# One 1250-row table half looked up, half gathered, in a recommender tower, and ids spread by full-height products

## The diff under test

The table of 1250 rows in position 1 of the lookup list (table 0) is looked up only for batch rows 256 to 511 (tiles 2 and 3); for tiles 0 and 1 it is a fourth table of the wide units. The one-hots of its group are 768 columns wide instead of 1024, its products 256 columns instead of 512, and there are 62 gathers instead of 60. The row buffers are seven of four instead of eight of three. The products that spread the ids over the partitions take 128 rows, of which 125 are zero, instead of 3; VectorE blanks them first. Two products with the identity between the spreading and the first lookup are left out.

```diff
+SHARED = 1
+GATHERED.insert(3, ONEHOT[SHARED])
-NWIDE = NGA % PER_DMA
+NWIDE = 4
-DMAS = NGA // PER_DMA
+DMAS = NGA // PER_DMA - 1
-UNIT_DMAS = 3
-ROW_BUFS = 8
+UNIT_DMAS = [NWIDE, NWIDE, NWIDE - 1, NWIDE - 1]
+ROW_BUFS = 7
...
-        ids_rows = sb("ids_rows", [SPREAD, B], i32)
-        ids_real = sb("ids_real", [SPREAD, B], f32r)
-        select = sb("select", [SPREAD, SPREAD, P], f32r)
+        ids_real = sb("ids_real", [P, B], f32r)
+        select = sb("select", [P, SPREAD, P], f32r)
+        ids_rows = ids_rep[0:SPREAD, ID_BUFS - 1, 0, :].bitcast(i32)
...
+        def columns(g):
+            return slice(HALF_B if SHARED in GROUPS[g] else 0, len(GROUPS[g]) * B)
+        def onehot_of(g, j):
+            return onehot[:, j % OH_BUFS].rearrange("p i b -> p (i b)")[:, columns(g)]
...
+            sp.wait_ge(ids_real_ready, 1)
             load_ids(2)
...
+                elif SHARED in GROUPS[g]:
+                    nc.scalar.activation(slot_of_all_rows(SHARED_SLOT, HALF_B, B), ps_lookup[g][:, 0, HALF_B:B], ACT.Copy)
+                    step = nc.scalar.activation(slot_of_all_rows(a + 1, 0, B), ps_lookup[g][:, 1], ACT.Copy)
...
-                    nc.vector.tensor_scalar(onehot[:, j % OH_BUFS, 0:n, :], ids, row_no[:, kind, c:c + 1], None,
+                    nc.vector.tensor_scalar(onehot_of(g, j), ids, row_no[:, kind, c:c + 1], None,
                                             ALU.is_equal).then_inc(onehot_ready, 1)
...
+            nc.vector.memset(ids_real[:, :].bitcast(f32), 0.0).then_inc(ids_blank, 1)
             dve.wait_ge(row_no_i_ready, 4)
...
-            nc.vector.tensor_copy(ids_real[:, :], ids_rows[:, :]).then_inc(ids_real_ready, 1)
+            dve.wait_ge(ids_blank, 1)
+            nc.vector.tensor_copy(ids_real[0:SPREAD, :], ids_rows[:, :]).then_inc(ids_real_ready, 1)
...
-                        matrix = onehot[0:k, (GROUP_START[g] + c) % OH_BUFS, j]
+                        b = slice(HALF_B if i == SHARED else 0, B)
+                        matrix, out = onehot[0:k, (GROUP_START[g] + c) % OH_BUFS, j, b], ps_lookup[g][:, j, b]
...
-            warm_up(4)
+            warm_up(2)
```

More of the change, by code:

```diff
@@ L55 @@
 GATHERED = [t for t in range(TABLES) if t not in ONEHOT]
+GATHERED.insert(3, ONEHOT[SHARED])
 NGA = len(GATHERED)
-NWIDE = NGA % PER_DMA
+NWIDE = 4
 LOOKUPS = ONEHOT
-LAST_SLOT = LAST[0]
-IN_SLOTS = ONEHOT[:LAST_SLOT] + [ONEHOT[pair[j]] for j in range(2) for pair in PAIRS_OF_LAST]
+LAST_SLOT = LAST[0] - 1
+IN_SLOTS = ONEHOT[:SHARED] + ONEHOT[SHARED + 1:LAST[0]] + [ONEHOT[pair[j]] for j in range(2) for pair in PAIRS_OF_LAST]
 SLOTS = [t + 1 for t in IN_SLOTS] + [0] + [t + 1 for t in GATHERED]
-DENSE_SLOT = NOH
-DMAS = NGA // PER_DMA
+DENSE_SLOT = NOH - 1
+DMAS = NGA // PER_DMA - 1
 TILE_DMAS = NWIDE + R * DMAS
@@ L67 @@
 GATHER_SLOT = WIDE_SLOT + NWIDE
-UNIT_DMAS = 3
-assert NWIDE == DMAS == UNIT_DMAS
-ROW_BUFS = 8
+SHARED_SLOT = WIDE_SLOT + NWIDE - 1
+UNIT_DMAS = [NWIDE, NWIDE, NWIDE - 1, NWIDE - 1]
+assert DMAS == NWIDE - 1
+ROW_BUFS = 7
 FP = 32
@@ L111 @@
 for tile in range(TILES):
-    UNITS.append((tile, None, 0, NWIDE))
+    UNITS.append((tile, None, 0, UNIT_DMAS[tile]))
     for r in range(R):
@@ L141, in tower @@
         index = sb("index", [P, TILES * TILE_DMAS], i32)
-        ids_rows = sb("ids_rows", [SPREAD, B], i32)
-        ids_real = sb("ids_real", [SPREAD, B], f32r)
-        select = sb("select", [SPREAD, SPREAD, P], f32r)
+        ids_real = sb("ids_real", [P, B], f32r)
+        select = sb("select", [P, SPREAD, P], f32r)
         ids_rep = sb("ids_rep", [P, ID_BUFS, 2, B])
+        ids_rows = ids_rep[0:SPREAD, ID_BUFS - 1, 0, :].bitcast(i32)
         dense_sb = sb("dense_sb", [P, TILES, D])
         dense_t = dense_sb.rearrange("d t (s q) -> d t s q", s=S)
-        rows = sb("rows", [P, ROW_BUFS, UNIT_DMAS, D])
+        rows = sb("rows", [P, ROW_BUFS, NWIDE, D])
         feat = sb("feat", [P, TILES, Q, S, FP])
@@ L169, in tower @@
         h2 = sb("h2", [P, M2, P])
-        y_sb = ids_rows[0:1, :].bitcast(f32)
+        y_sb = ids_rep[0:1, 0, 0, :]
         ps = ctx.enter_context(nc.psum_tensor("ps", [P, 8, BANK], f32))
@@ L198, in tower @@
         index_ready, dense_weights_ready = sem("index_ready"), sem("dense_weights_ready")
+        ids_blank = sem("ids_blank")
         ids_real_ready, select_ready, ids_spread, ids_rep_ready = (sem("ids_real_ready"), sem("select_ready"),
@@ L224, in slot_pairs, with ids_of @@
             return feat[:, :, :, :, a:a + 2].rearrange("d t q s i -> d (t q s) i")[:, b0:b1]
+        def columns(g):
+            return slice(HALF_B if SHARED in GROUPS[g] else 0, len(GROUPS[g]) * B)
+        def ids_of(g):
+            return ids_rep[:, g % ID_BUFS].rearrange("p i b -> p (i b)")[:, columns(g)]
+        def onehot_of(g, j):
+            return onehot[:, j % OH_BUFS].rearrange("p i b -> p (i b)")[:, columns(g)]
         def slots_of_last(half, j, b0, b1):
@@ L273, in _ @@
                     ).then_inc(rows_landed[u % ROW_BUFS], 16)
-                    if 3 * u + m + 1 <= PACED:
+                    if sum(unit[3] for unit in UNITS[:u]) + m < PACED:
                         pool.engine_nop().then_inc(gathers_issued, 1)
@@ L340, in make_select @@
                 act.wait_ge(ident_ready, 2)
-                nc.scalar.activation(select[:, :, :], ident[0:SPREAD, 0:SPREAD].unsqueeze(2).to_broadcast([SPREAD, SPREAD, P]),
+                nc.scalar.activation(select[:, :, :], ident[:, 0:SPREAD].unsqueeze(2).to_broadcast([P, SPREAD, P]),
                                      ACT.Copy).then_inc(select_ready, 1)
@@ L359, in lookup_evacuate @@
                 act.wait_ge(onehot_used, GROUP_START[g + 1])
-                a = GROUPS[g][0]
+                a = IN_SLOTS.index(ONEHOT[GROUPS[g][-1]]) + 1 - len(GROUPS[g])
                 if len(GROUPS[g]) == 1:
                     step = nc.scalar.activation(slot_of_all_rows(a, 0, B), ps_lookup[g][:, 0], ACT.Copy)
+                elif SHARED in GROUPS[g]:
+                    nc.scalar.activation(slot_of_all_rows(SHARED_SLOT, HALF_B, B), ps_lookup[g][:, 0, HALF_B:B], ACT.Copy)
+                    step = nc.scalar.activation(slot_of_all_rows(a + 1, 0, B), ps_lookup[g][:, 1], ACT.Copy)
                 else:
@@ L369, in act_one_hot @@
                 j, kind = GROUP_START[g] + c, 0 if CHUNKS[GROUPS[g][0]] == CHUNKS[0] else 1
-                ids, out = ids_rep[:, g % ID_BUFS], onehot[:, j % OH_BUFS]
+                ids, out = ids_of(g), onehot_of(g, j)
                 if g >= 2:
@@ L516, in one_hots @@
             def one_hots(g, c0, c1):
-                n = len(GROUPS[g])
-                ids = ids_rep[:, g % ID_BUFS, 0:n, :]
+                ids = ids_of(g)
                 if c0 == 0 and g < 2:
@@ L743, in lookup @@
                         piece = next((n for n, (a, b) in enumerate(PIECES[i]) if a == c), None)
-                        matrix = onehot[0:k, (GROUP_START[g] + c) % OH_BUFS, j]
+                        b = slice(HALF_B if i == SHARED else 0, B)
+                        matrix, out = onehot[0:k, (GROUP_START[g] + c) % OH_BUFS, j, b], ps_lookup[g][:, j, b]
                         if piece is not None:
                             pe.wait_ge(hi_ready, hi_order(i, piece))
-                        nc.tensor.matmul(ps_lookup[g][:, j], hi[0:k, RING_AT[i] + c], matrix, start=(c == 0), stop=False)
+                        nc.tensor.matmul(out, hi[0:k, RING_AT[i] + c], matrix, start=(c == 0), stop=False)
                         if piece is not None:
                             pe.wait_ge(lo_ready, hi_order(i, piece))
-                        last = nc.tensor.matmul(ps_lookup[g][:, j], lo[0:k, RING_AT[i] + c], matrix,
+                        last = nc.tensor.matmul(out, lo[0:k, RING_AT[i] + c], matrix,
                                                 start=False, stop=(c == CHUNKS[i] - 1))
```

## The program it belongs to

```python
e = stack([tbl_f[ids[:, f]] for f in range(26)], axis=1)        # 512 x 26 x 128
c = concatenate([dense[:, None, :], e], axis=1)                 # 512 x 27 x 128
inter = einsum('bfd,bgd->bfg', c, c)[:, iu, ju]                 # the 351 pairs above the diagonal
h = concatenate([dense, inter, dense], axis=1)                  # 512 x 607
h = maximum(h @ W_top1 + b_top1, 0)                             # 512
h = maximum(h @ W_top2 + b_top2, 0)                             # 256
y = h @ W_top3                                                  # 512 x 1
```

## Baseline

| | before |
|---|---|
| device time, median of 3 | 106.84 us |
| profiled execution: its own time / its span | 106.39 us / 104.6 us |
| TensorE matmul, busy | 98.9 us (95%) |
| TensorE weight loads, busy | 85.6 us (82%) |
| VectorE, busy | 61.3 us (59%) |
| ScalarE, busy | 52.5 us (50%) |
| GpSimd, busy | 67.8 us (65%), of which 60 gathers 66.1 us |
| bytes moved by DMA | 14.23 MB |

### One profiled run, no edit

One profiled execution on the slowest core, in us unless ns is written; L12 is line 12 of the kernel. 1 busy time (PEld: TensorE's weight loads), 2 busy tenths in 40 slices (PEclk: granted clock), 3 DMA queues, 4 the chain that ended last, 5 costly groups with the idle time before them and its releaser, 6 DMA issues.

```text
span 104.6 us, 3634 instructions
## 1 busy us (share of the span) xinstructions
PE 98.9 (95%) x1573; PEld 85.6 (82%) x1573; DVE 61.3 (59%) x122; ACT 52.5 (50%) x98; POOL 67.8 (65%) x71
## 2 busy tenths in 40 slices
PE   3999999999999999999999999999999899989991
PEld 3697886867888889899989897997998799878980
DVE  5499989699999998799824012622202722007232
ACT  6467699549979939917003333351122433413210
POOL 6777888877777877877787777777777773000000
PEclk9999999999999999999999999999999999999999
DMA  1899999999258999821211212221222122000000
GB/s 20 232 306 306 331 349 349 334 346 318 74 169 263 355 292 229 232 55 44 66 41 50 56 50 56 60 69 53 55 52 56 50 56 50 6 0 0 6 0 1
DMA packets 8225, 14.23 MB, mean 136 GB/s; under 512 B 2051, under 2 KB 4591, under 8 KB 8210
## 3 DMA queue, kind: packets, MB, share of 16 engines
q1 hardware_dynamic: 6289, 10.07, 30.8%
q0 software_dynamic: 1920, 3.94, 13.6%
HBM read 14.00 MB, written 0.00 MB: 134 GB/s over the span
## 4 chain that ended last, share of the span: by engine, by line
PE 73%; POOL 11%; DVE 6%; issue 6%; ACT 3%; POOLq 0%; DVEq 0%; ACTq 0%
PE ps L798 13%; PE ps L822 11%; POOL rows L270 10%; PE ps L747 9%; PE ps L750 8%; PE ps L767 7%; PE ps L789 6%; PE ps L771 6%; PE ps L873 6%; PE ps L815 3%; PE ps L880 2%; ACT hi L356 2%; PE ps L810 2%; DVE onehot L531 1%; DVE lo L513 1%
## 5 line engine op out<-in xcount | busy, mean ns | idle before, releaser
L270 POOL DMA_INDIRECT rows<-in_gather_tables,index x60 | 66.1, 1102 | 18.5 <-issue 17.7
L747 PE MATMUL ps<-onehot,hi 128*128 128x512 f32 (+2 forms) x60 | 25.1, 418 | 0.5 <-DVE onehot L531 0.5
L750 PE MATMUL ps<-onehot,lo 128*128 128x512 f32 (+2 forms) x60 | 24.4, 406 | 0.0
L402 ACT ACTIVATE feat<-ps 128x384 f32<-128x384 f32 (+2 forms) x17 | 8.5, 507 | 23.4 <-PE ps L789 23.4
L531 DVE TENSOR_SCALAR onehot<-ids_rep,row_no 128x1024 fp32r<-128x1024 int32 (+2 forms) x29 | 18.4, 681 | 3.0 <-POOLq L275 1.5
L767 PE MATMUL ps<-onehot,hi 128*128 128x256 f32 (+1 forms) x64 | 16.6, 297 | 0.2 <-DVE onehot L547 0.2
L771 PE MATMUL ps<-onehot,lo 128*128 128x256 f32 (+1 forms) x64 | 15.7, 282 | 0.0
L747 PEld LDWEIGHTS ps<-onehot,hi 128*128 128x128 f32 (+2 forms) x60 | 11.9, 198 | 3.7 <-DVE onehot L531 1.2
L513 DVE TENSOR_TENSOR lo<-raw,hi 128x1024 fp32r<-128x1024 f32 (+3 forms) x15 | 14.3, 969 | 0.7 <-ACT hi L356 0.4
L798 PE MATMUL ps<-feat 128*32 128x26 f32 x1024 | 13.7, 194 | 0.7 <-issue 0.5
L798 PEld LDWEIGHTS ps<-feat 128*32 128x32 f32 x1024 | 11.5, 109 | 3.4 <-issue 1.9
(11 more groups left out here) (53 smaller groups left out, 92.9 us busy)
## 6 DMA issues: line engine op xcount, KB each, us to landing
raw<-in_tbl SPq DMA_DIRECT2D x8, 448.0 KB
ids_rep<-in_ids_oh SPq DMA_DIRECT2D x4, 512.0 KB, 6.0
rows<-in_gather_tables,index POOLq DMA_INDIRECT x60, 5.0
w_pairs_sb<-in_w_pairs SPq DMA_DIRECT2D x1, 702.0 KB
raw<-in_tbl SPq DMA_DIRECT2D x2, 320.0 KB, 4.6
raw<-in_tbl SPq DMA_DIRECT2D x2, 256.0 KB
w_dense_sb<-in_w_dense SPq DMA_DIRECT2D x1, 512.0 KB
w_sb<-in_w SPq DMA_DIRECT2D x1, 512.0 KB
```

The source lines that it names most:

```text
L270: pool.indirect_dma_start(out=rows[:, u % ROW_BUFS, m, :], out_offset=None, in_=gather_tables, in_offset=bass.IndirectOffsetOnAxis(ap=inde ...
L747: nc.tensor.matmul(ps_lookup[g][:, j], hi[0:k, RING_AT[i] + c], matrix, start=(c == 0), stop=False)
L750: last = nc.tensor.matmul(ps_lookup[g][:, j], lo[0:k, RING_AT[i] + c], matrix, start=False, stop=(c == CHUNKS[i] - 1))
```

## Forecast, written ahead of the run

Bounds: early, VectorE's one-hots in lockstep with gathers; then TensorE; at the end, the last gather. Gaining 1.1 us early less 0.3 us of waiting left about 0.8 of 106.84 us: 106.0 us, 8 times in 10 between 105.0 and 107.2.

## Timing with the edit

About level: a run takes 0.47% less time than it did.

| | before | after |
|---|---|---|
| device time, median of 22 | 106.85 us | 106.25 us |
| lowest to highest | 106.29 to 107.47 | 105.96 to 107.48 |
| ratio to before, 95% interval | | 0.9953 (0.9934 to 0.9971) |
| profiled execution: its own time / its span | 106.39 / 104.6 us | 107.15 / 105.3 us |
| TensorE / VectorE / GpSimd busy | 98.9 / 61.3 / 67.8 us | 96.7 / 60.4 / 69.1 us |

A forecast was written before the change was run, and what follows sets the result against it.

The forecast's parts named there:

- TensorE is busy for 95% of the span but fed just in time, so its saving is only partly on the path: Group of table 0: TensorE loses 2.3 us of products and two warm-up products, gains two transposes of some 0.1 us each.
- VectorE saves 1.1 us and the gathers move up by as much: Early lookups: eight 768-column one-hots on VectorE take about 0.57 instead of 0.71 us each; gathers in lockstep gain about 1.1 us.
- The second limit, the last gather: End of the gather queue: last issue at 87.6 us, landing at 90.0 us; TensorE wants it earlier and waits some 0.3 us.
- seven row buffers suffice: Gather buffers: seven of four don't bind, since the buffers asked for were transposed 10 us before.
- TensorE keeps the gain to the end: After the early group TensorE is the bound again and keeps about 1 us; about 0.8 us remains after the last-gather wait.
- Fast spreading of the ids is worth nothing: Start of the kernel: faster id spreading or an earlier first lookup falls into slack set by the pace of gathers and one-hots.

## Review

### Why the prediction came out where it did

Forecast were 106.0 us (105.0 to 107.2), from 1.1 us gained early less 0.3 us of waiting for the last gather. Measured were 106.25 us against 106.85 us, ratio 0.9953 (0.9934 to 0.9971). Direction and range held; the sum did not hold term by term. That the total came close (0.6 us gained for 0.8) is luck in part: the early gain was half of what was forecast, nothing of it was left when the last transposes ended, and the difference between the medians lies, by the estimate at the end of this section, in a wait behind that point which the forecast did not have.

**The main cause.** The gain comes from VectorE's narrower one-hots (the 0-and-1 matrices by which a table is looked up), and without them it is gone: they let the gathers that take turns with them in the first 22 us move up by 0.56 us. With the one-hots of that table's group made 1024 columns wide again, and all else as changed, the ratio went from 0.9953 to 1.0035, the one-hot that begins at 22.28 us began at 22.97 us, the last gather was issued 0.72 us later (88.83 for 88.11 us), and TensorE's last transposes ended at 91.78 us instead of 90.98 to 91.11. So the narrower one-hots also pay for the two extra gathers, which without them would hold up the end. The 2.3 us of TensorE's work that the change removes are not the cause: put back on TensorE alone, they moved that one-hot by 0.04 us and gave 106.46 us, ratio 0.9972 (0.9944 to 1.0000), which is not clearly different from the changed kernel.

**TensorE is busy for 95% of the span but fed just in time, so its saving is only partly on the path: right.** Its busy time fell by 2.2 us (98.9 to 96.7), and between 10 and 30 us, where the lookups of that table lie, it was idle for 1.8 us instead of 0.45 us.

**VectorE saves 1.1 us and the gathers move up by as much: the mechanism right, the size wrong by half.** This is the step that failed. The one-hots did get as short as forecast: two took 1.15 us instead of 1.42. But VectorE waits there before its next one-hots until GpSimd is through with a gather, and that gather still had 0.29 us to go when VectorE was through (13.59 against 13.30 us), where before it had 0.15 us (13.88 against 13.73), and VectorE waited 0.36 us for it instead of 0.22. Of each 0.27 us saved, 0.13 us came through; over the stage 0.56 us instead of 1.1. The gather's own length (1.20 us where VectorE's two one-hots took 1.15) was left out of the term. The Trainium skill, page "SBUF — State Buffer", section "A bandwidth-pool intuition that's wrong", says that a DMA whose descriptors GpSimd writes is held up until VectorE's instruction has released the shared port, plus some 115 ns. The kernel before agrees (0.15 us), while the changed one shows 0.29 us, so a shorter instruction on VectorE does not end the gather by as much earlier.

**The second limit, the last gather: right in kind, early in time.** Forecast were an issue at 87.6 us, a landing at 90.0 us and a wait of 0.3 us. It was issued at 88.11 us and landed 2.56 us later, at 90.67 us. The shift of the issue is the half of the early gain that did not come, and 0.2 us are the landing. TensorE was idle for 0.63, 0.10 and 0.04 us before the last transpose in three executions, but the last three transposes took 1.3, 0.78 and 0.71 us instead of 0.48, so the gather cost about 0.8, 0.3 and 0.2 us, 0.4 us on average for the 0.3 us forecast. That seven row buffers suffice was right: the last gathers were issued 1.24 us apart, as before.

**TensorE keeps the gain to the end: wrong.** In three traces of the changed kernel the last transposes end at 90.98 to 91.11 us, in three of the kernel before at 90.76 to 91.21 us: 0.1 us later on average, not 0.8 us earlier. Of the early lead of 0.56 us, still whole at 38 us in all three traces, 0.42 us on average was left where the transposes of unit 17 begin (87.6 to 88.0 us), and the last gather took the rest.

**Fast spreading of the ids is worth nothing: right, as far as shown.** With it undone TensorE started its lookups 1.3 us later and at half rate until 8.4 us, and VectorE was at the same place at 22.3 us within 0.04 us; the ratio was 0.9987 (0.9947 to 1.0027) beside 0.9973 (0.9948 to 0.9998) for the changed kernel, which does not tell them apart.

**What the forecast did not see, and what stays open.** Behind the last transposes every execution takes 13.3 us more plus a wait of 0 to 1.04 us (the late wait), in which TensorE, by all that the traces show, lacks instructions: it always falls after 38 of the last 64 pair products before the change and after 40 of them in the changed kernel, and it ends 2.4 to 2.8 us after one packet of 0.02 MB on the instruction queue. By the medians (spans of about 105.05 and 104.45 us, taking 1.8 us off the times, as in the profiled executions) and by the ends of the transposes, this wait would be about 0.8 us in a usual execution before and 0.1 us in one of the changed kernel: an estimate from six traces, in which it was 0.46, 1.04 and 0.60 against 0.88, 0 and 0.60 us. So it is shown that the gain needs the lead of 0.56 us, since without it the gain is gone, but not by which road it reaches the median. One guess is that a TensorE that comes earlier and then stands before the last gather asks for its next instructions relatively sooner. The three traces do not bear it out: the execution that stood longest there (0.63 us) had the latest packet (91.6 us) and a late wait of 0.88 us, and the one without a late wait stood 0.10 us. A kernel without the two extra gathers, whose transposes ended 0.8 us earlier, waited 0.72 us behind them and was faster by no more than the noise (ratio 0.9934 against 0.9953): there, too, the late wait stood between earlier transposes and the end. No run held the instructions fixed and moved the gather, so this stays open.

### What to carry to other kernels

Where two engines take turns, a shorter step on one of them is worth only what the other's own length lets through: read both lengths and who ends last (here half of the 0.27 us per step came through). Before work is moved from lookups to a serial queue of gathers, add its time to the queue's last landing and compare with when that is wanted. And where single executions of one kernel differ by as much as the expected effect, subtract stages at named places in several traces, not two spans: here the first two spans said 0.7 us slower and the medians 0.6 us faster.

### What the runs showed of the hardware

TensorE seems to run out of instructions in a row of short products; the profile names nothing that it waited for, so this is inferred from the packet and the place. Pair products of 26 columns start 13.6 ns apart (50 in 0.68 us), and in their midst TensorE stopped for up to 1.04 us and went on 2.4 to 2.8 us after a single packet of 0.02 MB on the instruction queue; of the six executions of the two kernels, the one whose packet came at 90.8 us had no wait, and the five whose packet came at 91.1 us or later had one. It isn't the time of the packet alone that counts, but how soon TensorE gets to that place: without the two extra gathers it came 0.8 us earlier, the packet again came at 90.8 us, and it waited 0.72 us. The Trainium skill, page "Runtime: NRT & Kernel Launch", section "Instruction fetch mechanics", has the sequencer refill its memory in blocks of 16 KiB or 256 instructions and calls the cost of a boundary mostly hidden. The size and the place agree with that: the profile counts 1571 products of TensorE instead of 1573, and the stop comes two products later in its row (after 40 instead of 38). But in five of these six executions the cost was not hidden.

TensorE's first products ran at half rate: 512 columns started 0.43 us apart until 8.4, 9.7, 10.2 and 10.6 us in four traces with the ids spread by 3-row products, and 0.23 us apart from 6.34, 6.37 or 7.39 us on in three traces with 128-row products, of which 125 rows are zeros. The changed kernel thus reached the full rate sooner after products of full height, though two identity products had been left out as well, so which of the two matters isn't separated. The granted clock reads 1.00 in these stretches all the same (0 to 6, 6 to 10 and 10 to 20 us), so this is seen only in the spacing. The Trainium skill, page "TensorE: Matmul & The Clock Gate", section "Wait — 56ns, not 53.3ns?", gives 426.7 ns for 512 columns at 1.2 GHz and 215.7 ns at 2.4 GHz; the traces have 0.43 and 0.23 us.
